# Row maxima carried in two rows of the queries, with a new order of the heads' work and a group norm by channel halves

**Profile.** The page is one execution under the profiler, slowest core; times in us unless marked ns, Lnnn a source line. Parts: engine busy times, 40 slices in busy tenths (PEclk is TensorE's granted clock), DMA queues, the critical chain, the costliest instruction groups (busy, mean ns, idle before and its releaser), DMA issues.

```text
span 77.0 us, 1524 instructions
## 1 busy us (share of the span) xinstructions
PE 66.5 (86%) x577; PEld 53.4 (69%) x577; DVE 48.9 (63%) x106; ACT 47.1 (61%) x90; POOL 16.3 (21%) x51
## 2 busy tenths in 40 slices
PE   4995979998959999979999799998959999979850
PEld 4994849996856775824778689996847774924730
DVE  3745999989849856422256689989849866422210
ACT  5419986594889768561321189595889768571310
POOL 5873999300221122000003000000221132000000
PEclk9999999999999999999999999999999999999999
DMA  0958100000000000000000000000000000000003
GB/s 5 275 176 267 34 0 9 0 0 0 0 0 4 0 9 4 0 0 0 0 0 0 9 0 0 0 0 0 0 0 0 9 0 0 0 0 0 0 0 102
DMA packets 1558, 1.74 MB, mean 23 GB/s; under 512 B 328, under 2 KB 1162, under 8 KB 1552
## 3 DMA queue, kind: packets, MB, share of 16 engines
q1 hardware_dynamic: 1408, 1.56, 6.7%
q10 hardware_dynamic: 144, 0.10, 0.4%
HBM read 1.46 MB, written 0.20 MB: 22 GB/s over the span
## 4 chain that ended last, share of the span: by engine, by line
PE 71%; DVE 12%; ACT 9%; issue 3%; POOL 1%; DVEq 0%
PE ps L746 10%; PE ps L599 9%; PE ps L650 8%; PE ps L633 8%; PE ps L729 6%; PE ps L611 5%; PE ps L518 5%; ACT ks L283 3%; ACT qs L283 3%; PE ps L660 3%; PE ps L585 3%; PE ps L623 2%; PE ps L569 2%; DVE qs L395 2%; PE ps L691 2%
## 5 line engine op out<-in xcount | busy, mean ns | idle before, releaser
L410 DVE TENSOR_REDUCE nm<-ps 128x2 f32<-128x512 f32 x24 | 15.5, 686 | 2.9 <-PE ps L599 2.6
L325 ACT ACTIVATE pt<-ps 128x1024 f32<-128x1024 f32 x12 | 12.3, 1026 | 1.6
L283 ACT ACTIVATE qs<-ps 64x512 fp32r<-64x512 f32 x16 | 9.4, 590 | 1.0 <-PE ps L569 0.6
L599 PE MATMUL ps<-ks,qs 128*128 128x256 f32 x48 | 9.1, 296 | 0.8 <-DVE qs L395 0.7
L269 POOL CAST nmhl<-nm 128x4 fp32r<-128x4 f32 x12 | 2.3, 189 | 33.9 <-DVE nm L410 33.9
L599 PEld LDWEIGHTS ps<-ks,qs 128*128 128x128 f32 x48 | 7.0, 189 | 2.5 <-issue 1.6
L746 PE MATMUL ps<-zq,table 128*64 128x48 f32 x128 | 8.0, 216 | 0.0
L746 PEld LDWEIGHTS ps<-zq,table 128*64 128x64 f32 x128 | 7.9, 138 | 0.2 <-issue 0.2
L611 PE MATMUL ps<-qs,ks 128*128 128x256 f32 x48 | 8.0, 289 | 0.0
L633 PE MATMUL ps<-nmt,ones 128*128 128x512 f32 x24 | 7.9, 411 | 0.0
L611 PEld LDWEIGHTS ps<-qs,ks 128*128 128x128 f32 x48 | 6.8, 189 | 1.2 <-issue 0.8
(11 more groups left out here) (95 smaller groups left out, 107.0 us busy)
## 6 DMA issues: line engine op xcount, KB each, us to landing
win<-in_w_in_dram SPq DMA_DIRECT2D x4, 216.0 KB
xt<-in_x_dram SPq DMA_DIRECT2D x1, 192.0 KB, 2.6
wout<-in_w_out_dram SPq DMA_DIRECT2D x2, 96.0 KB
wout<-in_w_out_dram SPq DMA_DIRECT2D x2, 48.0 KB
out_dram<-res ACTq DMA_DIRECT2D x1, 96.0 KB, 1.7
out_dram<-res SPq DMA_DIRECT2D x1, 96.0 KB, 1.7
rel_raw<-in_rel_dram SPq DMA_DIRECT2D x1, 62.0 KB, 2.8
win<-in_w_in_dram SPq DMA_DIRECT2D x2, 2.2 KB
```

The lines of the kernel that those rows point to most:

```text
L283: return act.activation(dst, src, ACT.Copy, scale=scale)
L325: act.activation(pt[:, p, :, :, :].rearrange("p a k t -> p a (k t)"), ps[:, ST_BANK[p % 2]:ST_BANK[p % 2] + 2, :], ACT.Exp, scale=SCALE[l] ...
L410: dve.tensor_reduce(nm[:, p, a, :], ps[:, S_BANK[a], :].rearrange("p (t k) -> p t k", k=T), AX.X, ALU.max, negate=True).then_inc(max_sb, 1)
L599: last = mm(ps[:, S_BANK[a], t * T:(t + 1) * T], qs[:, 2 * p + a, t * P:(t + 1) * P], ks[:, 2 * p + a, :], start=True, stop=True)
```

**Old kernel.**

| What | us |
|---|---|
| time before, median of 2 (78.27 to 80.99) | 79.63 |
| the profiled execution, its own time | 78.73 |
| its span in the trace | 77.0 |
| TensorE busy (577 matmuls) | 66.5 |
| VectorE busy | 48.9 |
| ScalarE busy | 47.1 |
| GpSimd busy | 16.3 |

**Task.**

```python
z = gn(x, groups=32)
q, k, v = heads(z @ wq + bq), heads(z @ wk + bk), heads(z @ wv + bv)   # 12 heads x 256 tokens x 16
attn = scale * q @ k.T                       # 256 x 256 for each head
attn += einsum("bhwc,hkc->bhwk", q, Rh)[..., :, None] + einsum("bhwc,wkc->bhwk", q, Rw)[..., None, :]
out = softmax(attn) @ v
x = x + merge(out) @ wo + bo
```

**Modification.** The maxima are written by ScalarE into two of the 64 position rows of the queries (rows 64 and 65), whose key rows hold ones, so `add_max` is gone and `scores_t` waits for the maxima. Two rows come free since heights and widths keep 15 and 16 columns relative to the first height. The height table now holds differences (`step`, 16 x 16 for each layer) and is spread over heads by GpSimd, which also copies all one-hot rows of the keys. For layer 1 GpSimd makes all tables after the maxima of layer 0. The order of scores, maxima, exponentials and value products on TensorE and ScalarE is new; so is the order of the moves. The group norm works by channel halves (own load, own records, own deviation), and the relative tables are loaded from ScalarE's queue.

```diff
@@ loads
-            sp.dma_start(xt[0][:, :, :], x.rearrange("(k p) t -> p k t", p=CH)).then_inc(ld_x, 16)
+            for ic in range(NC):
+                sp.dma_start(xt[0][:, ic, :], x[ic * CH:(ic + 1) * CH, :]).then_inc(ld_x[ic], 16)
...
-                    sp.dma_start(rel_raw[:, :, :], rel).then_inc(ld_rel, 16)
+            act.dma_start(rel_raw[:, :, :], rel).then_inc(ld_rel, 16)
@@ GpSimd
-                pool.wait_ge(mv_sb, NC * l + NC)
-                pool.tensor_tensor(rstd[:, l, :], mv[:, l, :, 1], pow_exp[:, :],
-                                   ALU.pow).then_inc(rstd_sb, 1)
+                for ic in range(NC):
+                    pool.wait_ge(mv_sb, NC * l + ic + 1)
+                    pool.tensor_tensor(rstd[:, l, ic:ic + 1], mv[:, l, ic, 1:2], pow_exp[:, ic:ic + 1],
+                                       ALU.pow).then_inc(rstd_sb, 1)
...
+            def spread_steps(l, part):
+
+                pool.tensor_tensor(table_h[l][:, part, :, :, :].rearrange("p i k j -> p (i k) j"),
+                                   by_heads((step_hi, step_lo)[part][:, l, :, :].rearrange("p i k -> p (i k)").bitcast(F32),
+                                            HW * HW),
+                                   head_columns(HW * HW), ALU.mult).then_inc(tab_h, 1)
...
+            spread_steps(0, 0)
+            pool.wait_ge(parts_lo, 2)
+            spread_steps(0, 1)
+            pool.wait_ge(tab_h, 2)
+            pool.wait_ge(key_rows_sb, 6)
-            for n in range(2, 4):
+            for n in range(4):
                 pool.tensor_copy(key_onehots(n), onehots).then_inc(made_keys, 1)
...
             for p in range(PAIRS):
                 split_maxima(0, p)
+            split_steps(1)
+            for part in range(2):
+                spread_wide(1, part)
+                spread_steps(1, part)
+            pool.wait_ge(tab_w, 4)
+            pool.wait_ge(tab_h, 4)
             inverse_deviation(1)
@@ ScalarE
-                copy(nmt[0:4, p, :], ps[0:4, NM_BANK, 0:T]).then_inc(nmt_sb, 1)
+                copy(qs[64:66, 2 * p:2 * p + 2, :], ps[0:2, NM_BANK, :].rearrange("p (a t) -> p a t", t=T)
+                     ).then_inc(nmt_sb, 1)
@@ TensorE
             def turn_max(l, p):
...
+                for a in range(2):
+                    for t in range(TT):
+                        last = mm(ps[0:2, NM_BANK, a * T + t * P:a * T + (t + 1) * P], nmhl[:, p, a, t, :],
+                                  ident_r[:, :], start=True, stop=True)
+                last.then_inc(nmt_ps, 1)
...
-            def add_max(l, p):
-                if l == 0 and p == 0:
-                    pe.wait_ge(made_ones4, 1)
-                pe.wait_ge(nmt_sb, PAIRS * l + p + 1)
-                for a in range(2):
-                    last = mm(ps[:, ST_BANK[p % 2] + a, :].rearrange("k (t q) -> k t q", q=T), ones4[:, a, :],
-                              nmt[:, p, :].unsqueeze(1).to_broadcast([P, TT, T]),
-                              start=False, stop=True, skip_group_check=True)
-                last.then_inc(st_ps, 1)
...
+                scores(l, 2, 0)
                 turn_max(l, 0)
+                scores(l, 2, 1)
                 turn_max(l, 1)
+                scores_t(l, 0, 0)
+                scores_t(l, 0, 1)
+                scores(l, 3, 0)
+                scores(l, 3, 1)
+                turn_max(l, 2)
+                scores_t(l, 1, 0)
+                scores(l, 4, 0)
+                scores_t(l, 1, 1)
+                scores(l, 4, 1)
+                scores_t(l, 2, 0)
+                turn_max(l, 3)
...
```

More of the change, by code:

```diff
@@ L69, in attention_layers @@
         rel_raw = sb("rel_raw", [P, LAYERS, 2 * R])
-        rel_hi = sb("rel_hi", [P, LAYERS, 2 * R], F32R)
-        rel_lo = sb("rel_lo", [P, LAYERS, 2 * R], F32R)
-        table = [sb(f"table{l}", [P, 2, 2, R, G4], F32R) for l in range(LAYERS)]
+        rel_s = sb("rel_s", [P, LAYERS, 2, R])
+        wide_hi = sb("wide_hi", [P, LAYERS, R], F32R)
+        wide_lo = sb("wide_lo", [P, LAYERS, R], F32R)
+        step = sb("step", [P, LAYERS, HW, HW])
+        step_hi = sb("step_hi", [P, LAYERS, HW, HW], F32R)
+        step_lo = sb("step_lo", [P, LAYERS, HW, HW], F32R)
+        table_h = [sb(f"table_h{l}", [P, 2, HW, HW, G4], F32R) for l in range(LAYERS)]
+        table_w = [sb(f"table_w{l}", [P, 2, R, G4], F32R) for l in range(LAYERS)]
         xt = [sb(f"xt{l}", [CH, NC, T]) for l in range(LAYERS)]
@@ L173, in _, with step_args, by_heads, head_columns @@
             sp.wait_ge(stored, 32)
+        def step_args(l):
+            heights = rel_s[:, l, 0, :]
+            ahead = bass.AP(heights.tensor, heights.offset, [heights.ap[0], [1, HW], [1, HW]])
+            return ahead, rel_s[:, l, 0, 0:HW].unsqueeze(2).to_broadcast([P, HW, HW])
+        def by_heads(part, columns):
+            return part.unsqueeze(2).to_broadcast([P, columns, G4])
+        def head_columns(columns):
+            return head_mask[:, :].unsqueeze(1).to_broadcast([P, columns, G4])
         def rel_src(which, half):
@@ L229, in _, with key_row_ones @@
             pool.memset(pow_exp[:, :], -0.5).then_inc(zeroed, 1)
[L231 to L236, removed]
+            def key_row_ones(n):
+                row, steps, first = ((66, [-1, 0], 1), (81, [0, -1], 0), (97, [-1, 0], 1), (112, [0, -1], 0))[n]
+                pool.wait_ge(key_rows_sb, 2 + n)
+                pool.affine_select(out=onehot[:, first:, :], in_=onehot[:, first:, :], compare_op=ALU.not_equal,
+                                   fill=1.0, base=-row,
+                                   pattern=[[steps[0], HW - first], [steps[1], HW]],
+                                   channel_multiplier=1).then_inc(key_rows_sb, 1)
@@ L237, in _ @@
+            for n in range(3):
+                key_row_ones(n)
             inverse_deviation(0)
             pool.wait_ge(xn_sb, NC)
[L240 to L247, removed]
@@ L327, in probabilities, with last_probabilities, relative_rounded @@
                                scale=SCALE[l]).then_inc(p_sb, 1)
-            for l in range(LAYERS):
[L330 to L334, removed]
+            def last_probabilities(l, t):
+                act.wait_ge(st_ps, PAIRS * l + PAIRS)
+                act.activation(pt[:, PAIRS - 1, :, t, :],
+                               ps[:, ST_BANK[1]:ST_BANK[1] + 2, t * T:(t + 1) * T], ACT.Exp,
+                               scale=SCALE[l]).then_inc(p_sb, 1)
+            def relative_rounded(l, n):
+                which, half = REL_ORDER[n]
+                act.wait_ge(rel_ps, 4 * l + n + 1)
+                copy(rel_dst(rr_hi, which, half), rel_src(which, half)).then_inc(rr_hi_sb, 1)
+            for l in range(LAYERS):
+                if l == 1:
                     layer_input()
@@ L340, in _ @@
                         copy((zq, zk)[which][0:64, g, :], chunk_rows(which, g)).then_inc(z_hi, 1)
+                relative_rounded(l, 0)
+                relative_rounded(l, 1)
                 move(l, 0)
[L342 to L348, removed]
+                relative_rounded(l, 2)
+                move(l, 1)
+                relative_rounded(l, 3)
+                for n in range(2, 11):
                     move(l, n)
                 max_rows(l, 0)
-                move(l, 10)
-                probabilities(l, 0)
+                move(l, 11)
                 max_rows(l, 1)
-                move(l, 11)
-                max_rows(l, 2)
-                for p in range(1, PAIRS):
+                for p in range(PAIRS - 1):
                     probabilities(l, p)
@@ L411, in maxima, with relative_rest @@
                                       AX.X, ALU.max, negate=True).then_inc(max_sb, 1)
+            def relative_rest(l, n):
+                which, half = REL_ORDER[n]
+                dve.wait_ge(rr_hi_sb, 4 * l + n + 1)
+                dve.tensor_tensor(rel_dst(rr_lo, which, half), rel_src(which, half),
+                                  rel_dst(rr_hi, which, half).bitcast(F32),
+                                  ALU.subtract).then_inc(rr_lo_sb, 1)
             def out_columns(l, g):
@@ L483, in _ @@
                 move(l, 0)
-                for which in range(2):
-                    for half in range(2):
-                        n = 4 * l + 2 * which + half + 1
-                        dve.wait_ge(rr_hi_sb, n)
-                        dve.tensor_tensor(rel_dst(rr_lo, which, half), rel_src(which, half),
-                                          rel_dst(rr_hi, which, half).bitcast(F32),
-                                          ALU.subtract).then_inc(rr_lo_sb, 1)
-                        if which == 0 and half == 0:
-                            move(l, 1)
+                move(l, 1)
+                relative_rest(l, 0)
+                relative_rest(l, 1)
                 move(l, 2)
+                relative_rest(l, 2)
+                relative_rest(l, 3)
                 move(l, 3)
+                move(l, 4)
                 values(l)
-                maxima(l, 0)
```

(208 more changed lines are left out.)

199 lines of the change are left out of this document (111 added, 88 removed).

**Forecast.** TensorE was taken to set the pace of the attention by pairs, and ScalarE after the change. Gains of 4.0 + 1.0 - 0.6 = 4.4 us off 78.7 to 79.6 gave 74.6 us, range 71.5 to 77.8.

**Effect.** The edit saved 6.2% of the run time.

The changed kernel takes 73.91 us (median of 11 executions) against 78.76 us for the kernel before (median of 10 beside it). The ratio is 0.938, 95% interval 0.934 to 0.942: 4.8 us faster. Intervals, here and in the experiments, leave out slow executions (of the changed kernel two, of 79.46 and 80.64 us, whose granted clock reads 1.00 and of which no trace was kept), while medians hold all. The profiled execution took 74.08 us, its span is 72.3 us against 77.0.

What follows compares the result with a forecast made beforehand.

Steps and rivals of the forecast that it cites:

- the attention by pairs: Stage in each layer where TensorE set the pace; forecast about 9.7 us instead of 11.7, 2.0 us a layer, 4.0 in all.
- Now bounded by ScalarE: In the attention by pairs, without the products TensorE would need about 8.1 us a layer and ScalarE 9.6.
- The copy: ScalarE's copy of the maxima, from 256 to 512 columns: from 372 toward 590 ns, adding up to 1.3 us a layer.
- a new wait, of the transposed scores for the maxima: Before each layer's first exponential: a longer chain takes back 0.3 us a layer, 0.6 in all.
- The group norm and the boundary: Group norm by halves overlaps its steps, and layer 1's first product starts without its old wait: 1.0 us allowed in all.
- the first product of layer 1 no longer waits behind the low-rank products: At the start of layer 1: a wait claimed gone, within the 1.0 us allowed together with the group norm.
- The strongest way to the other side, GpSimd: Tables and one-hot rows some 3 us late in layer 0, layer 1's deviation delayed by 2: 80.5 us; slower given 0.05.
- table products of 3.3 us: On GpSimd: two products of 1,024 columns ahead of four casts, about 3.3 us each if at three times the cast's rate.

**Why the prediction was right.**

The prediction was 74.6 us in a range of 71.5 to 77.8; 73.91 was measured. Its mechanism held: the products that add the maxima cost TensorE time on the path, and without them ScalarE sets the pace of the attention by pairs. That the sum came so close is in part luck: it lacked a gain of 1.8 us in the tail and a loss of 1.7 us at the start, and these two cancel.

- **The main cause: the products that add the maxima are gone from TensorE, 1.5 us a layer.** With products of the same size put back into the changed kernel, and nothing else undone, it took 76.48 us instead of 73.91, and layer 1 (from its first input product to the last copy of the result), where TensorE runs at its full rate in both, 30.60 us instead of 29.09. Twice that is 3.0 us; the medians give 2.6, out of 4.8. The prediction forecast 2.0 us a layer for the attention by pairs. From the first to the last exponential the gain is 2.3 us; with the products put back 1.28 of it goes. The other 1.0, by subtraction, belongs to the new order, which moved work ahead of the first exponential and pays for it there.
- **"Now bounded by ScalarE": right.** ScalarE is busy 8.45 of 8.65 us while it takes the exponentials, one every 1.66 us. With its copies of the maxima halved, layer 1 fell by 0.81 us and TensorE took over the chain that ended last (80% of it, ScalarE 2%). The copy was forecast to go from 372 toward 590 ns; it takes 586.
- **What the prediction did not see: the tail, 0.9 us a layer.** It gave no term to the new place of the second group's transposition, behind the third group's value product. With it put back between them, layer 1 took 0.91 us more and layer 0 (to the statistics of layer 1) 0.86 in the traces (the whole kernel 1.3 us more by the medians, with a start that came 0.6 us sooner in that trace). This is the second cause, and it is pure order: TensorE no longer stands while VectorE copies 128x256 out of PSUM (0.43 us) for it.
- **The term that was mis-sized: the way to the first exponential.** The sum had a new wait, of the transposed scores for the maxima, take back 0.3 us a layer. From the first input product to the first exponential layer 1 lost 1.08 us (15.06 to 16.14). More work stands ahead of the first exponential now: TensorE's position rows of the third group (they start at 51.89 us, 5.0 ahead of it, and in the kernel before at 58.07, 0.2 behind it) and ScalarE's copy of the second pair's maxima. Three copies of 0.59 us by ScalarE stand one behind the other just before it. No run moved one of these back alone.
- **What the prediction did not price: TensorE's rate at the start, 1.7 us lost.** The changed kernel multiplies zeros for 2.63 us at the start, the kernel before for 3.70. In the changed kernel the input products of layer 0 then run at half rate, one every 0.427 us instead of 0.216, until about 11 us. With 33 products of zeros instead of 23 they took 2.83 us in all instead of 4.98, layer 0 fell from 30.78 to 29.05 us and the kernel to 72.6. The gain of the change would have been 6 us with this one number left as it was.
- **The group norm and the boundary: near in size, in part unshown.** Forecast 1.0 us in all; the start gave 0.43 and the boundary between the layers 0.37. The start is not clear of its scatter: the first input product comes at 6.44, 6.89 and 7.05 us in three traces of the new order with 33 products of zeros, at 6.98 and 7.30 in two of the old. The boundary is the same in all traces of either order (3.45 us before, 3.08 after), but no run undid the halves alone. The reason given, that the first product of layer 1 no longer waits behind the low-rank products, holds only in part: four of these products (0.65 us; before, 0.69) and VectorE's addition to the weights (0.41 us; before, 0.55) are still on the chain ahead of it. Another 0.35 came at the end, from the last copy of the result to the end of the span, and no run explains it.
- **The strongest way to the other side, GpSimd, did not come.** The rival was that GpSimd would make its tables and one-hot rows too late. It asked for table products of 3.3 us; they took 1.89. The tables and one-hot rows of layer 0 came 2.3 and 4.1 us before their use, and the tables of layer 1 end at 35.98 us, 3.5 ahead of GpSimd's next deviation. The Trainium skill ("GPSIMD Engine Reference", 3.1 Elementwise) has about 2.6 cycles per element for such a product with two inputs at 1.2 GHz, an estimate of 2.2 us for 1,024 columns; the trace's 1.89 is a little less.

The products alone do not make the gain in the old order either: with their work cut out of the kernel before, layer 1 fell by 1.09 us (31.32 to 30.23) and the exponentials of two pairs still stood 2.05 us apart. In layer 1 the products (1.51) and the transposition (0.91) make 2.42 us if they simply add up, which no run tried, and it gained 2.23; the rest of the new order costs 0.2 there. Layer 0 gained 1.32: the products at the same 1.51 and the transposition (0.86), less the lost 1.73, make 0.64 and leave 0.7 us. With 33 products of zeros in the changed kernel the way from the first input product to the first exponential is the same in both layers (16.13 and 16.14 us), while in the kernel before it was 15.92 in layer 0 and 15.06 in layer 1, so what made layer 0 longer there is gone. ScalarE's one-hot copies and VectorE's tables for layer 1 left that layer, which would account for it, but no run isolates it.

**What to carry to other kernels.**

When work leaves the engine that sets the pace, ask at once what the next engine's cycle is: here only 1.5 of the 2.8 us of products in a layer came back. Filler work that keeps TensorE at its rate is part of the timing of what follows; when the start is shortened, look at the spacing of the first real products, not only at when they start. A product that waits for another engine's copy costs that round trip unless independent products stand in front of it.

**What the runs showed of the hardware.**

- TensorE's rate at the start does not show in the granted clock. The windows of the changed kernel from 6.87 to 11.70 us say 1.00 while products of 256 columns start 0.427 us apart; later, and in the kernel before, they start 0.216 apart. So the spacing says half of the full rate, the lower level (1.2 of 2.4 GHz). Transfers do not explain it: after 8.00 us the DMA engines are busy 0.05 or less and the spacing stays. The products until then had been 2.63 us of zeros, the small ones of the group norm with short gaps, and twelve more of zeros. The input products of layer 0 took 4.98, 4.22 and 3.54 us in three traces with 23 products of zeros, and 2.83 to 2.87 in five traces with 33, two of them in the old order of work, so the moment of the rise also moves from run to run. The Trainium skill ("TensorE: Matmul & The Clock Gate", Part 1) has the lower level as the default and says that activity releases it; the traces agree, as in all eight the first products of zeros start 0.107 us apart and later ones of the same size 0.056. A fall in the middle of an execution does show: 0.73 from 16 to 25 us in the trace of the kernel before with its products cut to 16 columns. In the windows the granted clock stands third from the end, the DMA share after it:

```profile
6.87:8.00 1.13, 1.13 (x3) 0.95 (x4) 1.00 0.89 253
8.00:9.40 1.40, 1.40 (x5) 1.13 (x4) 1.00 0.05 15
```

- ScalarE's copy of 2 partitions x 512 columns takes 586 ns, that of 64 x 512 takes 592 and that of 2 x 256 takes 372: the columns count, and from 2 to 64 partitions it makes no difference.
- GpSimd takes 1,892 ns for a product with two inputs and 1,024 columns, and 834 ns for a cast of 768: 1.85 and 1.09 ns a column.
